# Choosing the experts chunk by chunk, between the experts of the chunk before

### Which function is being tuned?

```python
logits = x @ router_w                                     # 32 experts in 8 groups of 4
scores = sigmoid(logits)
grouped = (scores + router_bias).reshape(T, 8, 4)
top2, _ = top_k(grouped, 2)
_, top_groups = top_k(top2.sum(-1), 4)                    # 4 groups of 8 stay
masked = where(group not in top_groups, 0, grouped).reshape(T, 32)
_, idx = top_k(masked, 8)                                 # 8 experts a token
w = take_along_axis(scores, idx, -1)
w = w / w.sum(-1, keepdims=True) * 2.5
routed = sum over the 8 of  w * (silu(x @ w_gate[e]) * (x @ w_up[e])) @ w_down[e]
shared = (silu(x @ sw_gate) * (x @ sw_up)) @ sw_down
out = layernorm(x + routed + shared)
```

### Which lines change?

The choice is computed for one chunk at a time. The first chunk's is ahead of the experts, in the same order of operations as before but on a quarter of the columns, and TensorE now turns it ahead of the first gate and up products rather than behind them. The choice of each later chunk is cut into six portions on VectorE, one after each of experts 2 to 7 of the chunk before. TensorE turns it after expert 30's gate and up products of that chunk, ScalarE copies it out after expert 29, and SyncE stores it in between the loads for experts 29 and 30. The loops over chunks are written out on all four engines.

```diff
 # SyncE
+        def keep_choice(c):
+            cols = slice(CHUNK * c, CHUNK * c + CHUNK)
+            sp.wait_ge(r_te.sem, r_te.at(c + 1))
+            sp.dma_start(rw_dram[:, cols], r_wt[:, cols]).then_inc(r_st.sem, 16)
...
         def load_chunk(c, last):
+            sp.wait_ge(r_st.sem, r_st.at(16 * (c + 1)))
+            with sp.Fori(0, NEX // 2 - 2) as i:
+                load_pair(c, i)
+            if not last:
+                keep_choice(c + 1)
+            load_pair(c, NEX // 2 - 2)
...
-        sp.wait_ge(r_te.sem, r_te.at(NCH))
-        sp.dma_start(rw_dram, r_wt[:]).then_inc(r_st.sem, 16)
-        sp.wait_ge(r_st.sem, r_st.at(16))
+        keep_choice(0)
 # VectorE
-        step(v.tensor_scalar(flat(r_s), flat(r_m), 1.0, None, ALU.add))
-        step(v.reciprocal(flat(r_s), flat(r_s)))
...
+        def choose(c, part):
+            ts = slice(TPC * c, TPC * c + TPC)
...
+            if part == 0:
+                step(v.tensor_scalar(f2(r_s), f2(r_m), 1.0, None, ALU.add))
+                step(v.reciprocal(f2(r_s), f2(r_s)))
...
+        for part in range(ROUTE_PARTS):
+            choose(0, part)
...
             expert(NEX * c + 1, 1)
-            with dve.Fori(1, NEX // 2) as i:
+            if not last:
+                for part in range(ROUTE_PARTS):
+                    expert(NEX * c + 2 + part, part % 2)
+                    choose(c + 1, part)
+            with dve.Fori(1 if last else 1 + ROUTE_PARTS // 2, NEX // 2) as i:
 # ScalarE
+        choice_out(0)
+        for c in range(NCH - 1):
+            with act.Fori(0, NEX // 2 - 2) as i:
+                for j in range(2):
+                    expert(NEX * c + 2 * i + j, j)
+            choice_out(c + 1)
+            with act.Fori(NEX // 2 - 2, NEX // 2) as i:
...
 # TensorE
+        def turn_choice(c):
+            pe.wait_ge(r_sel.sem, r_sel.at(c + 1))
+            if c:
+                pe.wait_ge(tail_used.sem, tail_used.at(5 * NT + TPC * (c - 1)))
+                take_waits()
+            for s in range(TPC):
+                ins = nc.tensor.transpose(ps[0:NE, 7 if c else 4, TILE * s:TILE * s + TILE], r_m2[:, TPC * c + s, :],
+                                          ident[0:TILE, 0:TILE])
+            ins.then_inc(r_tr.sem, 1)
+
+        turn_choice(0)
         pe.wait_ge(e_xl.sem, e_xl.at(1))
         gate_up(0, 0, 0)
         gate_up(0, 1, 1)
-        pe.wait_ge(r_sel.sem, r_sel.at(1))
-        for c in range(NCH):
...
+            if not last:
+                turn_choice(c + 1)
             for e in range(NEX - 5, NEX - 1):
                 down(c, e, e % 2)
                 if e + 2 < NEX:
                     gate_up(c, e + 2, e % 2)
```

More of the change, by code:

```diff
@@ L56, in at @@
         return count + self.credit
+ROUTE_PARTS = 6
 class Chain:
@@ L471, in load_routing, with load_pair @@
                          ).then_inc(e_tld[j].sem, 16)
-        def load_chunk(c, last):
[L475 to L480, removed]
+        def load_pair(c, i, last=False):
+            for j in range(2):
+                e = 2 * i + j
+                load_routing(c, e, j)
+                load_gate_up(NEX * c + e + 2, e + 2, j)
+                load_down(NEX * c + e + 1, e + 1, 1 - j)
+        def keep_choice(c):
+            cols = slice(CHUNK * c, CHUNK * c + CHUNK)
+            sp.wait_ge(r_te.sem, r_te.at(c + 1))
+            sp.dma_start(rw_dram[:, cols], r_wt[:, cols]).then_inc(r_st.sem, 16)
+        def load_chunk(c, last):
+            sp.wait_ge(r_st.sem, r_st.at(16 * (c + 1)))
[4 more added lines that the diff above has]
+            load_pair(c, NEX // 2 - 2)
             for j in range(2):
@@ L492, in _ @@
         load_down(0, 0, 0)
-        sp.wait_ge(r_te.sem, r_te.at(NCH))
-        sp.dma_start(rw_dram, r_wt[:]).then_inc(r_st.sem, 16)
-        sp.wait_ge(r_st.sem, r_st.at(16))
-        with sp.Fori(0, NCH - 1) as c:
-            load_chunk(c, False)
-        load_chunk(NCH - 1, True)
+        keep_choice(0)
+        for c in range(NCH):
+            load_chunk(c, c == NCH - 1)
         store_result()
@@ L795, in _ @@
         dve.wait_ge(r_ex.sem, r_ex.at(1))
-        flat = lambda t: t[:].rearrange("p a b -> p (a b)")
         def step(ins):
@@ L800, in step @@
             dve.wait_ge(ch.sem, ch.all())
-        step(v.tensor_scalar(flat(r_s), flat(r_m), 1.0, None, ALU.add))
-        step(v.reciprocal(flat(r_s), flat(r_s)))
[L804 to L842, removed]
+        def choose(c, part):
+            ts = slice(TPC * c, TPC * c + TPC)
+            one = lambda t: t[:, ts]
+            quad = r_sb[:, ts, :].rearrange("p t (g e) -> p (t g) e", e=4)
+            f2 = lambda t: t[:, ts].rearrange("p t g -> p (t g)")
+            f3 = lambda t: t[:, ts].rearrange("p t g e -> p (t g) e")
+            c3 = lambda t: t[:, ts].rearrange("p t g e -> p t (g e)")
+            if part == 0:
+                step(v.tensor_scalar(f2(r_s), f2(r_m), 1.0, None, ALU.add))
+                step(v.reciprocal(f2(r_s), f2(r_s)))
+                step(v.tensor_tensor(r_sb[:, ts, :], r_s[:, ts, :], r_b[:].unsqueeze(1).broadcast_to([TILE, TPC, NE]), ALU.add))
+            elif part == 1:
+                v.tensor_tensor(f3(r_hi), quad[:, :, 0:2], quad[:, :, 2:4], ALU.max).then_inc(ch.sem, ch.one())
+                step(v.tensor_tensor(f3(r_lo), quad[:, :, 0:2], quad[:, :, 2:4], ALU.min))
+                v.tensor_tensor(f2(r_g1), f3(r_hi)[:, :, 0], f3(r_hi)[:, :, 1], ALU.max).then_inc(ch.sem, ch.one())
+                v.tensor_tensor(f2(r_g2), f3(r_hi)[:, :, 0], f3(r_hi)[:, :, 1], ALU.min).then_inc(ch.sem, ch.one())
+                step(v.tensor_tensor(f2(r_g3), f3(r_lo)[:, :, 0], f3(r_lo)[:, :, 1], ALU.max))
+                step(v.tensor_tensor(one(r_g2), one(r_g2), one(r_g3), ALU.max))
+                step(v.tensor_tensor(one(r_g1), one(r_g1), one(r_g2), ALU.add))
+            elif part == 2:
+                for t in range(TPC * c, TPC * c + TPC):
+                    other = r_g1[:, t, :].unsqueeze(1).broadcast_to([TILE, NG, NG])
+                    own = r_g1[:, t, :].unsqueeze(2).broadcast_to([TILE, NG, NG])
+                    v.tensor_tensor(r_c1[:, t, :, :], other, own, ALU.is_gt).then_inc(ch.sem, ch.one())
+                    v.tensor_tensor(r_c2[:, t, :, :], other, own, ALU.is_equal).then_inc(ch.sem, ch.one())
+                dve.wait_ge(ch.sem, ch.all())
+            elif part == 3:
+                step(v.tensor_tensor(c3(r_c2), c3(r_c2), r_lt[:].rearrange("p g e -> p (g e)").unsqueeze(1).broadcast_to(
+                    [TILE, TPC, NG * NG]), ALU.mult))
+                step(v.tensor_tensor(f3(r_c1), f3(r_c1), f3(r_c2), ALU.add))
+                step(v.tensor_reduce(f2(r_g2), f3(r_c1), AX.X, ALU.add))
+                step(v.tensor_scalar(one(r_g3), one(r_g2), TOPG - 0.5, None, ALU.is_lt))
+                step(v.tensor_tensor(r_m[:, ts, :].rearrange("p t (g e) -> p (t g) e", e=4), quad,
+                                     f2(r_g3).unsqueeze(2).broadcast_to([TILE, TPC * NG, 4]), ALU.mult))
+            elif part == 4:
+                for t in range(TPC * c, TPC * c + TPC):
+                    v.max(r_top[:, t, :], r_m[:, t, :]).then_inc(ch.sem, ch.one())
+                dve.wait_ge(ch.sem, ch.all())
+                for t in range(TPC * c, TPC * c + TPC):
+                    v.match_replace(r_m2[:, t, :], r_top[:, t, :], r_m[:, t, :], NEG).then_inc(ch.sem, ch.one())
+                dve.wait_ge(ch.sem, ch.all())
+            else:
+                step(v.tensor_scalar(one(r_m2), one(r_m2), NEG / 2, None, ALU.is_lt))
+                step(v.tensor_tensor(one(r_m), one(r_m2), one(r_s), ALU.mult))
+                step(v.tensor_reduce(one(r_den), one(r_m), AX.X, ALU.add))
+                step(v.reciprocal(one(r_rden), one(r_den)))
+                step(v.tensor_scalar(one(r_rden), one(r_rden), ROUTED_SCALE, None, ALU.mult))
+                v.tensor_tensor(one(r_m2), one(r_m), one(r_rden).unsqueeze(2).broadcast_to([TILE, TPC, NE]), ALU.mult
+                                ).then_inc(r_sel.sem, 1)
@@ L870, in _ @@
         expert(0, 0)
-        with dve.Fori(0, NCH - 1) as c:
-            chunk(c, False)
-        chunk(NCH - 1, True)
+        for c in range(NCH):
+            chunk(c, c == NCH - 1)
         norm(6)
@@ L1171, in _, with choice_out @@
                              ).then_inc(r_ex.sem, 1)
-        for c in range(NCH):
+        def choice_out(c):
             act.wait_ge(r_tr.sem, r_tr.at(c + 1))
-            copy(r_wt[0:NE, CHUNK * c:CHUNK * c + CHUNK], ps[0:NE, 4 + c, 0:CHUNK]).then_inc(r_te.sem, 1)
-        with act.Fori(0, NCH - 1) as c:
-            with act.Fori(0, NEX // 2) as i:
+            copy(r_wt[0:NE, CHUNK * c:CHUNK * c + CHUNK], ps[0:NE, 7 if c else 4, 0:CHUNK]).then_inc(r_te.sem, 1)
+        choice_out(0)
+        for c in range(NCH - 1):
+            with act.Fori(0, NEX // 2 - 2) as i:
+                for j in range(2):
+                    expert(NEX * c + 2 * i + j, j)
+            choice_out(c + 1)
```

(11 more changed lines are left out.)

### Where does the old version spend its time?

The page is one execution under the profiler, slowest core; times in us unless marked ns, Lnnn a source line. Parts: engine busy times, 40 slices in busy tenths (PEclk is TensorE's granted clock), DMA queues, the critical chain, the costliest instruction groups (busy, mean ns, idle before and its releaser), DMA issues. The chain is left out here.

```text
span 2893.8 us, 54513 instructions
## 1 busy us (share of the span) xinstructions
PE 2591.8 (90%) x17640; PEld 1730.1 (60%) x17640; DVE 1688.2 (58%) x2614; ACT 1253.3 (43%) x2370; POOL 1435.4 (50%) x1203
## 2 busy tenths in 40 slices
PE   4356999799999999999999999899888759999997
PEld 1113666355555555555555565577666648888886
DVE  4997777555555555555555233466645466666665
ACT  3112222354455555545555211244334436666654
POOL 0451555466656666665666300244435336565664
PEclk8566999799999999999999999999979779999999
DMA  2351110000000000000000200000000026565554
GB/s 71 93 145 49 32 32 19 27 12 11 11 11 11 15 12 11 11 11 11 11 14 7 66 1 0 2 0 0 0 1 0 10 88 165 151 169 155 165 164 135
DMA packets 88650, 137.19 MB, mean 47 GB/s; under 512 B 14789, under 2 KB 63285, under 8 KB 88598
## 3 DMA queue, kind: packets, MB, share of 16 engines
q1 hardware_dynamic: 88598, 136.49, 16.7%
HBM read 134.14 MB, written 2.31 MB: 47 GB/s over the span
## 5 line engine op out<-in xcount | busy, mean ns | idle before, releaser
L994 ACT ACTIVATE b_pt<-ps 125x448 f32<-125x448 f32 x768 | 400.0, 546 | 514.0 <-PE ps L1553 492.3
L1257 POOL TENSOR_TENSOR b_sum<-b_pt 125x448 f32<-125x448 f32 x384 | 431.6, 1144 | 265.8 <-PE ps L1578 246.6
L667 DVE TENSOR_REDUCE b_mx<-ps 112x1 f32<-112x500 f32 x768 | 460.5, 667 | 148.0 <-PE ps L1533 148.0
L1569 PE MATMUL ps<-b_pt,b_kvr 125*64 125x448 f32 x1536 | 331.4, 552 | 0.4 <-ACT q_ctx L880 0.4
L1551 PE MATMUL ps<-q_all,b_khi 128*125 (+1 forms) x768 | 299.6, 390 | 0.6 <-ACT b_q L984 0.6
L1533 PE MATMUL ps<-b_khi,b_q 96*112 96x500 f32 x768 | 292.5, 425 | 2.8 <-DVE b_klo L661 2.8
L1553 PE MATMUL ps<-b_q,b_klo 128*125 128x448 f32 x768 | 280.7, 365 | 0.0
L1363 POOL TENSOR_TENSOR e_gulo<-e_wgu,e_guhi 128x512 fp32r<-128x512 f32 x136 | 192.1, 1412 | 170.5 <-ACT e_guhi L880 168.8
L1839 PE MATMUL ps<-e_xhi,e_guhi 128*128 (+1 forms) x544 | 200.5, 369 | 10.4 <-issue 10.4
L1839 PE MATMUL ps<-e_xhi,e_gulo 128*128 (+1 forms) x544 | 200.2, 368 | 0.0
L1839 PE MATMUL ps<-e_xlo,e_guhi 128*128 (+1 forms) x544 | 199.7, 367 | 0.0
(11 more groups left out here) (243 smaller groups left out, 5063.9 us busy)
## 6 DMA issues: line engine op xcount, KB each, us to landing
e_wgu<-in_W_exp SPq DMA_DIRECT2D x136, 256.0 KB, 2.8
e_tw<-route_rows SPq DMA_DIRECT2D x136, 224.0 KB, 3.4
e_wd<-in_W_exp SPq DMA_DIRECT2D x136, 128.0 KB, 2.5
b_kv<-in_ctx SPq DMA_DIRECT2D x32, 375.0 KB
m_bb<-bc_rows SPq DMA_DIRECT2D x16, 672.0 KB, 6.5
m_cc<-bc_rows SPq DMA_DIRECT2D x16, 672.0 KB, 4.7
a_wq<-in_Wq SPq DMA_DIRECT2D x16, 128.0 KB, 2.1
a_wo<-in_Wo_T SPq DMA_DIRECT2D x16, 128.0 KB, 2.1
```

The costliest lines, as they stand in the source:

```text
L667: v.tensor_reduce(b_mx3[:, j, k // 3, k % 3:k % 3 + 1], ps[0:TILE, k % 3, 0:4 * KP], AX.X, ALU.max).then_inc(b_mxd.sem, 1)
L994: nc.scalar.activation(b_pt[:, c % 4, CHUNK * g:CHUNK * g + CHUNK], ps[0:KP, 3 + (2 * c + g) % 3, 0:CHUNK], ACT.Exp).then_inc(b_exp.sem, 1)
L1257: ins = p.tensor_tensor(b_sum[:, half], b_pt[:, 2 * u % 4, half], b_pt[:, 2 * u % 4 + 1, half], ALU.add)
L1569: ins = mm(ps[64 * g:64 * g + 64, 6, 0:CHUNK], b_kvr[:, c, :], b_pt[:, c % 4, CHUNK * g:CHUNK * g + CHUNK], start=c == 0, stop=c == KC - 1 ...
```

### How fast was the old version?

| | |
|---|---|
| measured, median of 3 | 2899.63 us |
| the profiled execution, its own time | 2895.66 us |
| its span in the profile | 2893.8 us |
| mean granted TensorE clock | 0.935 of full speed |
| TensorE busy (matmul) | 2591.8 us, 90% |
| VectorE busy | 1688.2 us, 58% |
| ScalarE busy | 1253.3 us, 43% |
| GpSimd busy | 1435.4 us, 50% |

### What was predicted before the run?

The prediction took a serial chain to bound the kernel ahead of the first expert, and TensorE from there on. Some 20 us gained less 17 us of costs made 3 us net, 2897 us, range 2880 to 2914.

### Did it help?

Change in run time: +0.58%.

The changed kernel takes 2916.67 us, median of 6 runs (2910.50 to 2922.67), against 2899.48 us for the kernel before in runs beside it. The ratio is 1.0058 (95% interval 1.0044 to 1.0071): slower by 17 us where 3 us were forecast as gained.

The account below looks back on a forecast made before the run.

Parts of the forecast that it names:

- all the costs between the experts: Between experts: 9 us for portions, 2.4 us for TensorE's extra turns, 6 us for late loads; together 17 us.
- these two terms: Between experts: 9 us for 18 portions on VectorE, and 6 us for late loads at the ends of chunks.
- The gain at the head: Ahead of the first expert: a shorter serial chain gains some 20 us, all of it on the path.
- VectorE's chain: Ahead of the first expert: VectorE's 29.4 us for the choice falls to an estimated 10 to 14 us.
- Turn and copy: Ahead of the first expert: one turn and one copy instead of four save about 4 us.
- The store: SyncE's store ahead of the first expert: a quarter of the bytes saves zero to 1 us.
- The portions: Between experts: 18 portions of some 1.4 us on VectorE, each charged 0.5 us of TensorE's time, 9 us.
- The room was there, as forecast: Inside an expert: VectorE has room on average, and part of a portion falls into its waits for ScalarE.
- The end of a chunk: Before a chunk's last experts: SyncE waits for ScalarE's copy, so row and weights come late; 2 us a chunk, 6 us.
- TensorE's turns: Between experts: TensorE's extra turns cost 0.8 us a chunk, 2.4 us.
- The forecast of 3 us gained: Whole kernel: some 20 us gain less 17 us costs, 2897 us; faster by over 0.2% had chance 0.38.
- The way to the other side: Most portions pass on 1 us, late loads cost 3 us a chunk: 29 against 20, 2909 us; slower's chance 0.27.

Follow-up runs that it names:

- the five experiments: In order: store one pair later (2895.14 us), portions left out (2889.96), both edits (2874.49), kernel before with loops written out (2891.22), 22 small portions (2900.17).

### Why was the prediction wrong?

**The main cause.** The change shortens the chain ahead of the first expert by 18.2 us, near the 20 us forecast, but loses more than that between the experts, at two places. With the later choices' portions left out and the store of the next choice moved behind the loads of experts 30 and 31, the kernel took 0.9906 of the time before, where the change itself took 1.0058; from the router's exponential to the end that is 560.1 us against 596.9. These two places together cost 36.8 us, and the forecast had charged 17 us for all the costs between the experts. Its sum failed at these two terms.

**The gain at the head: right in sum.** Forecast some 20 us, measured 44.53 - 26.38 = 18.15 us. Its parts were off and nearly cancelled, which is luck. VectorE's chain was put at 10 to 14 us and took 17.3, because a quarter of the columns did not make its first operations quick while GpSimd worked beside them. Turn and copy were put at a saving of about 4 us and saved 2.2 (from VectorE's end to the store 3.8 us before, 1.6 after). The store was put at a saving of 0 to 1 us and saved 4 (from its issue to the first load of a row 6.9 us before, 3.0 after).

**The portions: the term that was mis-sized most.** The prediction took a portion to be 1.4 us, and charged 0.5 us of TensorE's time for each, 9 us in all. With the portions left out alone the part from the exponential to the end fell by 23.3 us. In chunk 1 the six portions held VectorE for 15.3 us in sum, 2.6 us each, and TensorE idled 6.1 us behind them, waiting for the leading half of h: as an estimate, (15.3 - 6.1) / 6 = 1.5 us a portion were hidden and the rest was passed on. The room was there, as forecast; the portions were nearly twice their size. The trace shows why: an operation of 112x32 elements took 1.18 us while GpSimd's 1.30 us operation ran, and its like 0.18 us right behind it. The Trainium skill (SBUF — State Buffer, SBUF: two separate sides) says that VectorE's operations with two inputs from SBUF and GpSimd's share a pair of ports, and that the later one waits until the other is done; by that rule the trace agrees, as the 1.18 us end with GpSimd's operation. Nine operations beside GpSimd made the portions of chunk 1 longer by 6.9 us in all; without that they would come to an estimated 8.4 us, or the 1.4 us a portion that were forecast. The forecast took three quarters of the 29.4 us that the choice took in one piece, where GpSimd worked only during the first 12 us; between the experts it is busy for 60% of the time. And beside GpSimd an operation shrinks little with its columns: on a quarter of them the first eight operations at the head took 10.8 us instead of 12.1. With the same operations cut into 22 portions instead of six the loss over experts 2 to 29 fell from 24.9 to 10.0 us and TensorE's idle time there from 18.9 to 2.5 us: size against room is the larger part, and the rest stays open.

**The end of a chunk: mechanism right, size wrong.** The prediction said that SyncE would stand still until ScalarE has copied the next choice, and that a row and weights would be asked for late. It charged 2 us a chunk for that and 0.8 us for TensorE's turns, 8.4 us in all. With the store moved behind the loads of experts 30 and 31, and turns and copies kept, the part from the exponential to the end fell by 17.1 us, 5.7 us a chunk. SyncE stood still for 7.8 us, so that the row of expert 30 came 5.5 us after VectorE was free, and ScalarE, which works in order, waited 4.5 us for the weights of expert 32 before it could write h's leading half. Then the clock added to it: TensorE had idled 3.1 us, and over the next 4.6 us its granted clock was 0.50, the lower of its two levels (1.2 of 2.4 GHz), where the same experts before the change ran at 1.00. The turns are no part of this loss: with them in place, experts 29 to 33 took 44.9 us, as before the change.

**A gain that was not seen.** The prediction did not price that the loops over chunks are written out. That alone, in the kernel before, took 9.3 us off the part from the exponential to the end (ratio 0.9961, 0.9949 to 0.9973), with ScalarE's table loads down from 51 to 17. The change has this gain too: its experts 9 to 29 took 221.8 us, against 224.8 us before and 221.5 us with the loops alone written out. Without it the change would have lost more.

**The sum.** -18.2 (head, measured) - 9.3 (written-out loops) + 36.8 (portions and late loads) gives +9.3 us; measured were +13.3 us in this part, and the 4 us between are what the run with both places changed (560.1 us) lies above 583.6 - 18.2 - 9.3 = 556.1 us. Set against the kernel before with its loops written out, only 0.5 of these 4 us lie over experts 29 to 33, where the turns, copies and stores between the experts stand; 1.8 us lie over experts 2 to 9, most of it in one chunk that ran at a granted clock of 0.94 instead of 1.00; the rest was not taken apart. The forecast of 3 us gained thus failed at two sizes, both on the side of cost. The way to the other side that it named, 29 us of costs against 20 us of gain, has the right shape; it was too small.

### What carries over to other kernels?

When work moves from ahead of a loop into its gaps, price it from rows in which the other engines are as busy as they will be there: the same small VectorE operation took 0.18 us alone and 1.18 us beside GpSimd. Compare each portion with the room in the chain of one iteration (1.5 us here, an estimate), not with the engine's idle share. In a queue that issues in order, put a store that waits for a late result behind the loads that are due before it: moving it behind the loads for one pair of experts was worth 17 us.

### What was not expected of the hardware?

A short wait of TensorE cost more than its length. The windows of the changed kernel in chunk 1, with the wait and after it (busy us and instructions of TensorE, its weight loads, VectorE, ScalarE and GpSimd; then granted clock, DMA share, GB/s):

```profile
2604.00:2609.80 5.80, 2.79 (x14) 2.23 (x12) 1.29 (x3) 1.27 (x4) 0.46 (x1) 0.95 0.72 203
2609.80:2614.40 4.60, 4.52 (x12) 4.06 (x13) 3.87 (x4) 2.18 (x5) 3.13 (x3) 0.50 0.68 201
2614.40:2618.00 3.60, 3.60 (x15) 3.25 (x15) 1.38 (x3) 1.07 (x2) 1.03 (x2) 0.78 0.41 126
2618.00:2622.00 4.00, 4.00 (x21) 3.68 (x21) 2.38 (x4) 2.22 (x5) 2.97 (x3) 1.00 0.48 133
```

After 3.1 us of idling the matmuls ran at 0.50 for 4.6 us, and were at 1.00 again from 2618. Experts 29 to 33 of chunk 1, before and after the change:

```profile
2598.20:2613.16 14.96, 14.96 (x73) 13.26 (x72) 9.66 (x13) 10.35 (x19) 9.71 (x9) 1.00 0.58 167
```

```profile
2599.18:2620.36 21.18, 18.09 (x78) 16.10 (x77) 9.92 (x13) 8.22 (x18) 9.53 (x9) 0.84 0.45 131
```

Of the 6.2 us more, 3.1 us are idle time and 3.1 us work that took longer. A wait does not always do that: ahead of experts 2 to 9 of chunk 1 TensorE waited 1.9 us in both kernels without portions, and the stretch then ran at 1.00 in one and at 0.94 in the other. What decided it stays open.

The time ahead of the exponential, where all kernels hold the same work in the same order, was 2310.2 us in the profile before and 2315.5 after, but 2309.5, 2319.8, 2312.6, 2312.1 and 2327.4 us in the profiles of the five experiments (in the order told above, with the small portions last). These single executions follow no edit. So the 5.3 us ahead of the exponential are not put down to the change, and what of the measured 17 us goes beyond the 13.3 us of the changed part stays open.
